# Reordering ScalarE and VectorE within the slots of a fused graph-attention kernel

## The diff under test

ACT now takes the first exponential of group g ahead of the second exponential of group g-1. DVE clamps group g ahead of the Mish product of group g-1. In slot 2, DVE's message product and the two first scans now stand ahead of the building of the selectors (L1153); in the other slots the message product stays where it was. No instruction is added or taken away.

```diff
@@ -732,16 +732,16 @@
 
                     par, cols = g % 2, width(g) * P
 
+                    if i.exists:
+                        act.wait_ge(z_done, i.count(GROUPS, g + 1))
+                        act.activation(e_buf[:, par, :, 0:cols], z_ps[:, par, :, 0:cols], ACT.Exp).then_inc(exp_done, 1)
+
                     j, h = behind(i, g, 1)
                     if j.exists:
                         act.wait_ge(ln_done, j.count(GROUPS, h + 1))
                         w = width(h) * P
                         act.activation(e_buf[:, 1 - par, :, 0:w], e_buf[:, 1 - par, :, 0:w], ACT.Exp,
                                        scale=-1.0).then_inc(r_done, 1)
-
-                    if i.exists:
-                        act.wait_ge(z_done, i.count(GROUPS, g + 1))
-                        act.activation(e_buf[:, par, :, 0:cols], z_ps[:, par, :, 0:cols], ACT.Exp).then_inc(exp_done, 1)
 
                     j, h = behind(i, g, -2)
                     if j.exists:
@@ -1112,10 +1112,23 @@
                     dve.scalar_tensor_tensor(h_buf[:, par, :, 0:w], e_buf[:, par, :, 0:w], 0.5, z_ps[:, par, :, 0:w],
                                              ALU.subtract, ALU.mult).then_inc(h_done, 1)
 
+                def messages(j, h):
+
+                    dve.wait_ge(p_done, j.count(1, 1))
+                    sent = s_buf[:, j.buf, h:TILES:GROUPS, 0:D].rearrange("p j (h c) -> p j h c", h=HEADS)
+                    weights = p_ps.rearrange("p (j h) -> p j h", h=HEADS)[:, h:TILES:GROUPS, :]
+                    dve.tensor_tensor(sent, sent, weights[:, :, :, None].broadcast_to([P, width(h), HEADS, HD]),
+                                      ALU.mult).then_inc(msg_done, 1)
+
                 def slot(i, g):
 
                     par, cols = g % 2, width(g) * P
                     before, third, fourth, coming = i.shift(-1), i.shift(-3), i.shift(-4), i.shift(3)
+
+                    if i.exists:
+                        dve.wait_ge(exp_done, i.count(GROUPS, g + 1))
+                        dve.tensor_scalar(e_buf[:, par, :, 0:cols], e_buf[:, par, :, 0:cols], E_MAX, None,
+                                          ALU.min).then_inc(cut_done, 1)
 
                     j, h = behind(i, g, 1)
                     if j.exists:
@@ -1125,11 +1138,6 @@
                         refine_a(fourth.count(1))
                     if g == 0 and fourth.exists:
                         refine_b(fourth.count(1))
-
-                    if i.exists:
-                        dve.wait_ge(exp_done, i.count(GROUPS, g + 1))
-                        dve.tensor_scalar(e_buf[:, par, :, 0:cols], e_buf[:, par, :, 0:cols], E_MAX, None,
-                                          ALU.min).then_inc(cut_done, 1)
 
                     if g == 1 and third.exists:
                         dve.wait_ge(out_done, third.count(GROUPS, GROUPS))
@@ -1143,6 +1151,16 @@
                         dve.wait_ge(yx_done, third.count(1, 1))
                         dve.bn_stats(stats[:, :], yx[:, :]).then_inc(stats_done, 1)
 
+                    j, h = behind(i, g, 8)
+                    if g == 2 and j.exists:
+                        messages(j, h)
+                    if g == 2 and before.exists:
+                        dve.wait_ge(lt_done, i.count(1, 4))
+                        dve.wait_ge(pen_done, before.count(1, 1))
+                        dve.tensor_tensor_scan(fwd[:, :], pen_ps[:, 0:P], logit[:, :], -BIG, ALU.add, ALU.max)
+                        dve.tensor_tensor_scan(bwd[:, ::-1], pen_ps[:, 1:P + 1][:, ::-1], logit[:, ::-1], -BIG,
+                                               ALU.add, ALU.max).then_inc(scan_done, 1)
+
                     j, h = behind(i, g, -4)
                     if j.exists:
                         old = j.shift(-BUFS)
@@ -1168,12 +1186,8 @@
                         refine_d(fourth.count(1))
 
                     j, h = behind(i, g, 8)
-                    if j.exists:
-                        dve.wait_ge(p_done, j.count(1, 1))
-                        sent = s_buf[:, j.buf, h:TILES:GROUPS, 0:D].rearrange("p j (h c) -> p j h c", h=HEADS)
-                        weights = p_ps.rearrange("p (j h) -> p j h", h=HEADS)[:, h:TILES:GROUPS, :]
-                        dve.tensor_tensor(sent, sent, weights[:, :, :, None].broadcast_to([P, width(h), HEADS, HD]),
-                                          ALU.mult).then_inc(msg_done, 1)
+                    if g != 2 and j.exists:
+                        messages(j, h)
 
                     if g == 0 and fourth.exists:
                         dve.wait_ge(y_free, fourth.count(1, 1))
@@ -1189,12 +1203,6 @@
                         dve.sem_inc(dve_passed, 1)
                         dve.bn_aggr(mv[:, :], stats[:, :]).then_inc(mv_done, 1)
 
-                    if g == 2 and before.exists:
-                        dve.wait_ge(lt_done, i.count(1, 4))
-                        dve.wait_ge(pen_done, before.count(1, 1))
-                        dve.tensor_tensor_scan(fwd[:, :], pen_ps[:, 0:P], logit[:, :], -BIG, ALU.add, ALU.max)
-                        dve.tensor_tensor_scan(bwd[:, ::-1], pen_ps[:, 1:P + 1][:, ::-1], logit[:, ::-1], -BIG,
-                                               ALU.add, ALU.max).then_inc(scan_done, 1)
                     if g == 3 and coming.exists:
                         dve.wait_ge(lt_done, i.count(1, 4))
                         dve.tensor_scalar(dl[:, coming.buf, :], tcol[:, 0:TILES], tcol[:, 2 * TILES:2 * TILES + 1], None,
```

## What the kernel has to compute

```python
sent = jnp.einsum('ed,dhk->ehk', nodes[senders], Wi) + bi
recv = jnp.einsum('ed,dhk->ehk', nodes[receivers], Wj) + bj
x = mish(sent + recv)                       # x * tanh(softplus(x))
logits = jnp.einsum('ehk,k->eh', x, a_w) + a_b
maxs = jax.ops.segment_max(logits, receivers, num_segments=n)
unnorm = jnp.exp(logits - maxs[receivers])
denom = jax.ops.segment_sum(unnorm, receivers, num_segments=n)
weights = unnorm / denom[receivers]
messages = sent * weights[:, :, None]
out = jax.ops.segment_sum(messages, receivers, num_segments=n)
# result: layernorm(nodes + out)
```

## The kernel as it stood

| | before |
|---|---|
| median of 3 runs | 2432.7 us (2432.07 to 2433.78) |
| profiled execution | 2433.01 us, span 2431.4 us |
| mean granted TensorE clock | 0.987 of full speed |
| PE busy | 2279.8 us, 94% |
| DVE busy | 2108.2 us, 87% |
| ACT busy | 2047.7 us, 84% |
| POOL busy | 1716.2 us, 71% |

### Its profile

The page is one execution under the profiler, slowest core; times in us unless marked ns, Lnnn a source line. Parts: engine busy times, 40 slices in busy tenths (PEclk is TensorE's granted clock), DMA queues, the critical chain, the costliest instruction groups (busy, mean ns, idle before and its releaser), DMA issues.

```text
span 2431.4 us, 59390 instructions
## 1 busy us (share of the span) xinstructions
PE 2279.8 (94%) x17807; PEld 1768.7 (73%) x17807; DVE 2108.2 (87%) x5175; ACT 2047.7 (84%) x2980; POOL 1716.2 (71%) x1829
## 2 busy tenths in 40 slices
PE   3997799999999999999999999999999999999997
PEld 2775577777777777777777777777777777777775
DVE  4776589899899999999998889999998999999987
ACT  1343899999999999999999999999999999999994
POOL 3565777777777777777777777777777777777770
PEclk8998999999999999999999999999999999999999
DMA  6787444444444444444444444444444444444440
GB/s 179 275 296 250 129 128 130 130 128 128 127 127 125 123 126 125 125 123 126 124 126 123 126 124 124 125 126 124 124 124 126 125 124 124 125 126 125 134 119 21
DMA packets 167462, 329.27 MB, mean 135 GB/s; under 512 B 46331, under 2 KB 92001, under 8 KB 167378
## 3 DMA queue, kind: packets, MB, share of 16 engines
q0 software_dynamic: 90208, 252.28, 34.7%
q1 hardware_dynamic: 77202, 76.35, 10.6%
HBM read 273.42 MB, written 56.64 MB: 136 GB/s over the span
## 4 chain that ended last, share of the span: by engine, by line
PE 45%; DVE 29%; ACT 12%; issue 11%; DMA 2%; DVEq 1%; POOL 1%; SPq 0%; POOLq 0%; ACTq 0%
PE pm L951 17%; DVE s_buf L1175 7%; PE z_ps L892 6%; PE z_ps L889 6%; DVE sel L1153 5%; DVE e_buf L1131 5%; ACT e_buf L780 4%; ACT e_buf L789 4%; ACT e_buf L739 4%; PE pm L904 4%; PE pm L925 3%; PE z_ps L849 3%; DVE h_buf L1112 2%; PE pm L941 1%; PE pm L932 1%
## 5 line engine op out<-in xcount | busy, mean ns | idle before, releaser
L658 POOL DMA_INDIRECT s_buf<-sent_rows,src_i x1605 | 1596.3, 995 | 549.2 <-issue 514.6
L951 PE MATMUL pm<-s_buf,sel 128*128 128x264 f32 x3210 | 794.8, 390 | 2.1 <-DVE y L1164 2.1
L1112 DVE SCALAR_TENSOR_TENSOR h_buf<-e_buf,z_ps 128x1024 f32<-128x1024 f32 (+1 forms) x428 | 494.1, 1154 | 184.7 <-ACT e_buf L739 172.4
L951 PEld LDWEIGHTS pm<-s_buf,sel 128*128 128x128 f32 x3210 | 583.6, 192 | 80.3 <-issue 3.2
L892 PE MATMUL z_ps<-selT,r_buf 128*128 128x512 f32 (+1 forms) x1712 | 585.3, 423 | 0.0
L780 ACT ACTIVATE e_buf<-e_buf 128x1024 f32<-128x1024 f32 (+1 forms) x428 | 430.6, 1006 | 146.3 <-DVE e_buf L1131 135.0
L889 PE MATMUL z_ps<-ident,s_buf 128*128 128x128 f32 x3210 | 492.5, 273 | 15.0 <-DVE h_buf L1112 6.8
L1175 DVE TENSOR_TENSOR s_buf<-s_buf,pm 128x1024 f32<-128x1024 f32 (+1 forms) x428 | 487.8, 1140 | 0.2 <-ACT s_buf L769 0.2
L889 PEld LDWEIGHTS z_ps<-ident,s_buf 128*128 128x128 f32 x3210 | 402.5, 141 | 114.1 <-issue 13.1
L739 ACT ACTIVATE e_buf<-e_buf 128x1024 f32<-128x1024 f32 (+1 forms) x428 | 430.1, 1005 | 13.6
L789 ACT ACTIVATE e_buf<-e_buf 128x1024 f32<-128x1024 f32 (+1 forms) x428 | 430.7, 1006 | 10.3
(11 more groups left out here) (108 smaller groups left out, 1517.3 us busy)
## 6 DMA issues: line engine op xcount, KB each, us to landing
r_buf<-received_rows SPq DMA_DIRECT2D x107, 256.0 KB, 2.9
s_buf<-sent_rows,src_i POOLq DMA_INDIRECT x1605
received_rows<-rhl POOLq DMA_DIRECT2D x98, 256.0 KB, 3.3
x_buf<-in_x_dram SPq DMA_DIRECT2D x106, 128.0 KB
out_dram<-y_buf SPq DMA_DIRECT2D x106, 128.0 KB
sent_rows<-sr POOLq DMA_DIRECT2D x98, 128.0 KB, 3.1
xt<-in_x_dram SPq DMA_DIRECT2D x97, 128.0 KB, 3.5
sel<-dst_padded POOLq DMA_DIRECT2D x3, 781.5 KB, 6.1
```

The lines of the kernel that those rows point to most:

```text
L658: pool.indirect_dma_start(out=s_buf[:, k, t, 0:D], out_offset=None, in_=s_dram, in_offset=bass.IndirectOffsetOnAxis(ap=src_i[:, k, t:t + 1 ...
L951: last = pe.matmul(acc_ps, sel[:, j.buf, t, :], s_buf[:, j.buf, t, :], start=t == 0, stop=h == GROUPS - 1 and t + GROUPS >= TILES)
L1112: dve.scalar_tensor_tensor(h_buf[:, par, :, 0:w], e_buf[:, par, :, 0:w], 0.5, z_ps[:, par, :, 0:w], ALU.subtract, ALU.mult).then_inc(h_don ...
```

## Forecast, written ahead of the run

Bound: a serial circle from z to z through PE, 5.57 us in slots 1 and 2, PE's own work in slots 3 and 0. 21.5 against 20.16 us a window adds about 145 us over 107 windows: 2565 us, range 2495 to 2610.

## Measured

Slower: a run takes 4.8% more time than it did.

The changed kernel takes 2548.8 us (median of 4 runs, 2548.14 to 2551.86) against 2433.14 us before: 1.0476 times as long, 95% interval 1.0463 to 1.0488, or 115.7 us more. The prediction was 2565 us in a range of 2495 to 2610.

What follows compares the result with a forecast made beforehand.

Steps and rivals of the forecast that it cites:

- the hand-overs and the first weight load: In slots 1 and 2, the time between steps from z to z plus PE's first weight load: estimated 0.4 of 5.57 us.
- Slot 3: Slot with a three-tile operation in the circle, like slot 0: predicted to stay near PE's own work, about 5.0 us.
- the 145 us forecast: Over the whole kernel: 1.3 to 1.4 us more in each of 107 windows, from 21.5 us against 20.16.
- the scan wait as a gain: PE's wait for the second of the first scans should vanish: 0.6 us a window, about 66 us over 107 windows.
- the way to a time of 2375 us: z runs far enough ahead of ACT that the new circle never closes; only PE's scan wait goes. Faster by over 0.2%: 6%.
- the circle of ACT and DVE: In the windows before the change, ACT's and DVE's loop was said to be almost as long as PE's nearly full work.
- DVE's wait for the second exponential: On DVE, this wait was to shrink as the clamp is put ahead of it; no size given.

## Afterwards

### Why the prediction was right, and where it was off

- **The main cause was named, and it is shown.** The kernel is 115.7 us slower because PE's next z now waits for a Mish product that itself waits, through the second exponential, for the z before. The prediction said that the second exponential, once behind the first, makes z, first exponential, second exponential, Mish product and the next z run one after another, as the Mish product frees the PSUM buffer. In the trace after the change each of these starts within 0.14 us of the end of the one before it, or back to back on ACT, and PE waits for the Mish product in two slots of each window, 0.73 us in the mean. With ACT's order alone put back the kernel took 2457.8 us against 2548.8: 91.0 us of the 115.7 us. In two kernels with identical instructions, where one-input passes stand for the Mish product, moving z's wait from those passes to the first exponential took the time from 2488.5 to 2423.1 us.
- **The size of slots 1 and 2 was right within 0.13 us.** A window (15 tiles, 107 times) has four slots, each from one group's z to the next on PE. 5.57 us were predicted for each of these two, measured were 5.44 and 5.48. The term that was mis-sized is the hand-overs and the first weight load, estimated at 0.4 us. They were 0.04 (z to first exponential), 0.10 (second exponential to Mish product) and 0.14 (Mish product to z), 0.28 together.
- **Slot 3 was taken too long, slot 0 not.** Predicted about 5.0 and 5.4 us, measured 4.82 and 5.43 in one window of the trace. PE's wait for the scans, 0.6 us a window in the profile's list of waits, costs more than that list shows: from the start of the selector transposes to the start of the product that carries the scans' result it was 1.41 us in a window before, with a wait of 0.75 shown, and 0.49 us after. The four slots of that window make 21.17 us, predicted 21.5; over the whole kernel a window went from 20.15 to 21.21 us. The 0.3 us between 21.5 and 21.21 make up about the 29 us between the 145 us forecast and the 115.7 us measured.
- **A step of the prediction failed: the scan wait as a gain.** It called the vanishing wait for the scans worth about 66 us, and the way to a time of 2375 us rested on it. With the scans (and the message product ahead of them) moved alone the kernel took 2433.9 us, 1.0002 times the kernel before (0.9992 to 1.0011). PE's wait went, and ACT's wait for the clamp rose from 117.3 to 160.0 us in the same stretch. The wait did lie on the chain of work that ended last (PE 45% of it before), but the circle of second exponential, Mish product, clamp, square and logarithm was about as long and took over (ACT 42%, PE 8%). Only on top of the two swaps did the early scans save time, 34 us.
- **The balance before was read, but not used.** The prediction said that PE was nearly full and the circle of ACT and DVE almost as long. That is what the chains show, and it already speaks against a gain of 66 us from PE's wait alone. It did not spoil the forecast of 2565 us, as that was built from slot lengths after the change against the measured 20.16 us before.
- **DVE's wait moved.** The prediction had DVE's wait for the second exponential shrink. It did, from 133.6 us (400 to 2300 us, before) to 53.4 us (400 to 2400 us, after), but DVE now waits 156.4 us for the first exponential, ahead of the clamp.
- **The clamp's place costs too.** The prediction saw no cost in it. In slots 1 and 2 of the full change it has none to see, as the second exponential ends later than the clamp. With ACT's order put back, the clamp stands in the circle instead, and the kernel is 23.9 us slower than with the scans alone.
- The Trainium skill, Perfetto Trace Analysis, under Optimization Strategy, says that the same gap repeating on the engine that should be saturated can mean too few PSUM or SBUF buffers for the next tile. Here PE's gap ahead of z repeats in 189 slots between 400 and 2400 us, and it is a wait for a PSUM buffer; but the number of buffers did not change, only how long the last reader holds one.

### What to carry to other kernels

Before two independent instructions of one engine are swapped, ask what each releases. An instruction that leads to a buffer being freed (here the second exponential, then the Mish product) must not stand behind one that waits for the next use of those buffers, or double buffering turns into a serial chain. Write down each circle with its durations: the longest sets the pace, and removing a wait from it gives back no more than the distance to the next longest. Here a wait of 0.6 us a window on an engine that is 94% busy went, and the time stayed.

### What the runs showed of the hardware

- Reading both inputs of a 128x1024 DVE product from SBUF, instead of one from PSUM, left the product as long as it was (1.23 against 1.22 us) but raised the mean gather on POOL from 994 to 1161 ns. Gathers that started during the product rose from 946 to 1557 ns, the longest to 2087. That kernel took 2623.6 us against 2548.8, though PE's wait for the product was cut.
- PE's idle time ahead of an instruction, as the profile lists it, can be less than what the wait costs: 0.75 us listed where the instruction came 0.92 us earlier without the wait (1.41 against 0.49 us after the start of the transposes ahead of it).
- The gathers are close to being the next limit. With one-input passes in place of the Mish product and PE's wait moved to the first exponential, 15 gathers at 1032 ns and 305 ns between them were a whole window, 20.05 us.
